# Leaving out TensorE's products of zeros between the layers of an eight-core hybrid network

### What is the reference?

```python
x = x + _L0_attn_a_ref(_layernorm(x), ...)   # state-space layer, 48 heads
x = x + _L0_ffn_ref(_layernorm(x), ...)      # 16 experts (top 4) and shared ones, 256 rows
x = x + _L0_attn_b_ref(_layernorm(x), ...)   # token shift and a decaying sum
x = x + _L0_ffn_ref(_layernorm(x), ...)
x = x + _L1_attn_a_ref(_layernorm(x), ...)   # linear attention with decay
x = x + _L1_ffn_ref(_layernorm(x), ...)      # 8 experts (top 2)
x = x + _L1_attn_b_ref(_layernorm(x))        # dilated attention in segments
x = x + _L1_ffn_ref(_layernorm(x), ...)

def _layernorm(x, axis=-1, eps=1e-05):
    m = jnp.mean(x, axis=axis, keepdims=True)
    v = jnp.var(x, axis=axis, keepdims=True)
    return (x - m) / jnp.sqrt(v + eps)

# _L0_attn_b_ref
x_cat = jnp.roll(x, -shift_len, axis=1)
x_shift = jnp.einsum('btd,ed->bte', x_cat, W_shift) * g + x * (1.0 - g)
x_norm = (x_shift - mu) * jax.lax.rsqrt(var + LN_EPS) * ln_gamma + ln_beta
wkv = jnp.exp(-u * jax.nn.sigmoid(x_norm @ W_key.T)) * (x_norm @ W_value.T)
# state = state * w + wkv_t over the rows; output = states @ W_output

# _L1_ffn_ref
logits = jnp.tanh(xt @ Wg1.T) @ Wg2.T        # top 2 of 8, softmax -> scores
h = jax.nn.silu(jnp.einsum('td,ehd->teh', xt, Wup) + bup)
down = jnp.einsum('teh,eoh->teo', h, Wdown) + bdown
out = jnp.einsum('te,teo->to', scores, down)
```

### Which lines change?

43 of the 89 products of `keep_warm` are left out: those behind the state-space layer (2), in the transposes ahead of `experts(0)` (3), behind it (6), in and around the token-shift layer (2, 5, 3, 4, 5, 2), behind `experts(1)` (1), in the linear attention (2), ahead of `own_experts(0)` (3 and 3) and ahead of `own_experts(1)` (2). The parameter `between` goes with them. The 10 at the start stay, and so do the 36 between the two own expert layers (12, 7, 4, 13). Nothing that reaches the output changes.

```diff
--- before.py
+++ after.py
@@ -1354,15 +1354,13 @@
                 for _ in range(n):
                     pe.matmul(bank, zerob[:, 0:P], zerob[:, :], start=True, stop=True)
 
-            def transpose_xn(layer, order=range(NT), between=0):
+            def transpose_xn(layer, order=range(NT)):
                 for i, t in enumerate(order):
                     pe.wait_ge(xn_ready, NT * layer + i + 1)
                     for k in range(KD):
                         to = PS[(2, 5)[t]][:, 0:P] if layer == 3 and k else PS[6 + t][:, k * P:k * P + P]
                         ins = pe.transpose(to, XN[:, t, k * P:k * P + P], ident)
                     ins.then_inc(xt_in_psum, 1)
-                    if i == 0:
-                        keep_warm(PS[3], between)
 
             def project(to, weights, moving):
 
@@ -1513,10 +1511,8 @@
 
                     pe.matmul(PS[7], zerob[:, 0:P], zerob[:, :], start=True, stop=False, skip_group_check=True)
             gated_transposed(STEPS - 1)
-            keep_warm(PS[0], 1)
             pe.wait_ge(residual_ready, 1)
             project_out(STEPS - 1)
-            keep_warm(PS[3], 1)
 
             def experts(f):
                 def router(t):
@@ -1594,17 +1590,15 @@
                 down(N2 - 2)
                 down(N2 - 1)
 
-            transpose_xn(1, between=3)
+            transpose_xn(1)
             experts(0)
-            keep_warm(PS[3], 6)
-
-            transpose_xn(2, between=2)
+
+            transpose_xn(2)
             pe.wait_ge(time_ready, 3)
             for i, t in enumerate((1, 0)):
                 pe.wait_ge(xt_ready, NT * 2 + i + 1)
                 project(PS[(0, 4)[t]][:, 0:D], lambda k: XT[:, k, (1 - t) * P:(1 - t) * P + P], lambda k: W3[:, k, 0:D]).then_inc(shift_in_psum, 1)
-            keep_warm(PS[3], 5)
-            transpose_xn(3, order=(1, 0), between=3)
+            transpose_xn(3, order=(1, 0))
 
             for i, t in enumerate((1, 0)):
                 pe.wait_ge(xt_ready, NT * 3 + i + 1)
@@ -1612,16 +1606,13 @@
                 project(kv_bank(t), lambda k: W3[:, k, D:D + P], lambda k: XT[:, k, t * P:t * P + P]).then_inc(kv_in_psum, 1)
             for t in range(NT):
                 pe.matmul(PS[(2, 4)[t]][:, 0:D], ident, X[:, t, :], start=True, stop=False)
-            keep_warm(PS[0], 4)
             for t in range(NT):
                 pe.wait_ge(states_ready, t + 1)
                 pe.matmul(PS[(2, 4)[t]][:, 0:D], ST[:, t * P:t * P + P], WO3[:, :], start=False, stop=True).then_inc(out3_in_psum, 1)
-            keep_warm(PS[3], 5)
-            transpose_xn(4, between=2)
+            transpose_xn(4)
             experts(1)
 
 
-            keep_warm(PS[0], 1)
             pe.wait_ge(residual_ready, NT * 4)
             for t in range(NT):
                 ins = pe.matmul(PS[3][:, 0:D], own_rows[t], X[:, t, :], start=t == 0, stop=t == NT - 1)
@@ -1691,7 +1682,6 @@
                 pe.matmul(result_bank(g), KVM[:, g, :], QE5[:, g * P:g * P + P], start=True, stop=False, skip_group_check=True)
             attend((0, 1))
             attend((2, 3))
-            keep_warm(PS[5], 2)
             pe.wait_ge(uo_ready, 1)
             pe.matmul(PS[3][:, 0:D], UO[:, P:2 * P], WO5[:, 1, :], start=True, stop=False)
             pe.wait_ge(osq_ready, 2)
@@ -1747,9 +1737,7 @@
 
             upward_bias(0)
             upward_bias(1)
-            keep_warm(PS[4], 3)
             transpose_own(6)
-            keep_warm(PS[7], 3)
             own_experts(0)
             keep_warm(PS[7], 12)
 
@@ -1776,7 +1764,6 @@
             ins.then_inc(av_in_psum, 1)
             keep_warm(PS[7], 13)
             transpose_own(8)
-            keep_warm(PS[7], 2)
             own_experts(1)
```

### What did one profiled run look like?

One profiled execution on the slowest core, in us unless ns is written; L12 is line 12 of the kernel. 1 busy time (PEld: TensorE's weight loads), 2 busy tenths in 40 slices (PEclk: granted clock), 3 DMA queues, 4 the chain that ended last, 5 costly groups with the idle time before them and its releaser, 6 DMA issues.

```text
span 298.9 us, 5556 instructions; the slowest of 8 cores (292.6 to 298.9 us)
## 1 busy us (share of the span) xinstructions
PE 276.0 (92%) x1800; PEld 230.7 (77%) x1808; DVE 219.3 (73%) x529; ACT 181.1 (61%) x499; POOL 203.2 (68%) x211
## 2 busy tenths in 40 slices
PE   6799999999999989878999996898999979999994
PEld 2687787878888868668999974498999957585573
DVE  3367988888898967849988886469999844446434
ACT  1389997979979693446987841367776503132122
POOL 3373799999999988378999888567999521103001
PEclk9599999999999999999988999999999989999999
DMA  6976398877665599057000000000000000000000
GB/s 102 252 263 190 73 298 228 225 299 263 212 244 180 108 318 348 2 159 299 3 0 3 1 2 0 1 0 2 2 1 3 0 0 2 0 2 0 0 0 21
DMA packets 11389, 30.71 MB, mean 103 GB/s; under 512 B 2240, under 2 KB 3424, under 8 KB 10976
## 3 DMA queue, kind: packets, MB, share of 16 engines
q1 hardware_dynamic: 11360, 30.35, 32.9%
HBM read 30.16 MB, written 0.18 MB: 102 GB/s over the span
## 4 chain that ended last, share of the span: by engine, by line
PE 39%; DVE 15%; issue 5%; ACT 4%; POOL 4%; DVEq 0%; POOLq 0%; ACTq 0%
PE BANKS L1555 5%; PE BANKS L1556 5%; PE BANKS L1557 5%; PE BANKS L1577 3%; PE BANKS L1578 3%; PE BANKS L1579 3%; PE BANKS L1715 2%; PE BANKS L1370 2%; POOL rstd L430 2%; PE BANKS L1355 2%; PE BANKS L1732 1%; ACT RBE L670 1%; DVE M L1047 1%; POOL RBE L550 1%; DVE XD L1147 1%
## 5 line engine op out<-in xcount | busy, mean ns | idle before, releaser
L539 POOL TENSOR_TENSOR UL<-WU,UH 128x512 fp32r<-128x512 f32 x40 | 51.8, 1294 | 11.7 <-ACT UH L785 9.5
L1555 PE MATMUL BANKS<-XH,UH 128*128 128x256 f32 x152 | 43.6, 287 | 0.0
L1556 PE MATMUL BANKS<-XL,UH 128*128 128x256 f32 x152 | 43.2, 284 | 0.0
L1557 PE MATMUL BANKS<-XH,UL 128*128 128x256 f32 x152 | 43.1, 284 | 0.0
L545 POOL TENSOR_TENSOR DL<-WD,DH 128x256 fp32r<-128x256 f32 x40 | 29.8, 745 | 1.4 <-ACT DH L790 1.4
L1557 PEld LDWEIGHTS BANKS<-XH,UL 128*128 128x128 f32 x152 | 29.5, 194 | 0.0
L1555 PEld LDWEIGHTS BANKS<-XH,UH 128*128 128x128 f32 x152 | 29.4, 193 | 0.0
L1556 PEld LDWEIGHTS BANKS<-XL,UH 128*128 128x128 f32 x152 | 29.4, 193 | 0.0
L670 ACT ACTIVATE RBE<-RBE,ncum 128x128 f32<-128x128 f32 x88 | 27.9, 394 | 0.0
L1167 DVE SCALAR_TENSOR_TENSOR X<-BANKS,CW,X 128x256 f32<-128x256 f32 x64 | 27.9, 474 | 0.0
L1493 PEld LDWEIGHTS BANKS<-XTOK,M 128*128 128x128 f32 x192 | 23.2, 192 | 2.0 <-issue 1.0
(11 more groups left out here) (301 smaller groups left out, 768.6 us busy)
## 6 DMA issues: line engine op xcount, KB each, us to landing
RBE<-cum_rows SPq DMA_DIRECT2D x11, 512.0 KB, 6.0
WU<-in_wu SPq DMA_DIRECT2D x10, 512.0 KB, 9.3
WX<-in_wx SPq DMA_DIRECT2D x6, 512.0 KB, 8.3
WZ<-in_wz SPq DMA_DIRECT2D x6, 512.0 KB, 7.9
WO<-in_wout SPq DMA_DIRECT2D x6, 512.0 KB, 9.1
WD<-in_wd SPq DMA_DIRECT2D x10, 256.0 KB, 9.4
H<-in_h SPq DMA_DIRECT2D x6, 256.0 KB, 8.6
WX<-in_w SPq DMA_DIRECT2D x1, 1024.0 KB, 6.9
```

Source lines behind the costliest of these rows:

```text
L539: pool.tensor_tensor(UL[:, n % RING, :], WU2[:, n % N2, :], UH[:, n % RING, :].bitcast(FP32), op=ALU.subtract).then_inc(ul_ready, 1)
L1555: pe.matmul(to, high, XH[:, k, :], start=k == 0, stop=False)
L1556: pe.matmul(to, high, XL[:, k, :], start=False, stop=False)
L1557: ins = pe.matmul(to, low, XH[:, k, :], start=False, stop=k == KD - 1)
```

### What were the times without the change?

| | before |
|---|---|
| time, median of 3 runs | 299.3 us (298.42 to 299.55) |
| profiled execution, its own time | 300.67 us |
| its span on the slowest core (core 0) | 298.9 us |
| spans of the cores | 292.6 (core 2) to 298.9 us |
| mean granted TensorE clock of the cores | 0.965 (core 7) to 1.000 (core 2) |
| busy: TensorE / VectorE / GpSimd / ScalarE | 276.0 / 219.3 / 203.2 / 181.1 us |
| chain that ended last: TensorE / VectorE / ScalarE / GpSimd | 39% / 15% / 4% / 4% |

### What did the forecast say?

A chain through VectorE, GpSimd, ScalarE and some TensorE pieces sets the time where the change acts; TensorE bounds the expert layers. 299.3 + 5.2 + 1.4 - 1.3 = 304.6 us; predicted 304.5, between 300.0 and 310.0.

### What happened to the run time?

Change in run time: +1.6%.

| | before | after |
|---|---|---|
| time, median of 4 runs each | 299.1 us (298.42 to 299.55) | 303.88 us (302.41 to 304.20) |
| ratio | | 1.016, 95% interval 1.0129 to 1.0192 |
| profiled execution, its own time | 300.67 us | 304.2 us |
| its span, slowest core | 298.9 us (core 0) | 302.4 us (core 3) |
| granted clock of the cores | 0.965 to 1.000 | 0.943 to 0.972 |

A forecast was written before the change was run, and what follows sets the result against it.

The forecast's parts named there:

- the lower clock follows stretches with little work for TensorE: Between the layers: after 2.19 of 4 us busy the clock was 0.57, an estimated 1.7 us of lost speed.
- the zeros were what kept the token-shift layer from thinning out: Stretches with zeros, 1.01 and 1.14 of 2 us busy, kept the full clock; without zeros they fall well below.
- experts(1) begins at the lower clock: Start of experts(1), behind the token-shift layer: begins at the lower clock, on the path, 1.7 us more, an estimate.
- experts(0), forecast at 1.7 us: Clock falls ahead of experts(0), which then begins at the lower clock, on the path: 1.7 us more, an estimate.
- the token-shift layer, forecast at 1.4 us: TensorE pieces on that layer's chain, among them 0.67 and 0.71 us, take up to twice as long: 1.4 us more.
- own_experts(0), forecast at 1.7 us: Clock falls ahead of own_experts(0), which then begins at the lower clock, on the path: 1.7 us more, an estimate.
- own_experts(1) loses nothing: Ahead of own_experts(1) the products of zeros that are kept hold the clock; no loss was counted there.
- 1.3 us saved by the zeros on the path: Two groups of three zeros show on the path, 0.65 us each; leaving them out saves 1.3 us.
- 5.2 us for three layers begun at the lower clock: experts(0), experts(1) and own_experts(0) each begin at the lower clock, on the path: 3 x 1.7 = 5.2 us, an estimate.
- The other side: Real work keeps the clock, or only the slowest core's existing loss remains: 298.0 us; within 0.5% 0.12, faster 0.13.

### Why was the prediction right on the time, and which of its terms were not?

- **The main cause.** The change makes the kernel slower, 299.1 to 303.88 us, because TensorE's clock falls to its lower level where the products of zeros had filled the waits of the chain between the layers. On the slowest core of the changed kernel the clock is 0.50 from 180 to 204 us, in the token-shift layer and into experts(1). With the 27 zeros of that layer put back alone the kernel took 299.76 us, 0.4% over before, and that layer again 17.9 us instead of 20.1 to 21.3; with every zero in its place but 43 of them cut from 512 to 64 columns it took 302.64 us.
- **Right: the lower clock follows stretches with little work for TensorE, and the zeros were what kept the token-shift layer from thinning out.** It does not follow each time: on the slowest core of the changed kernel 2.74 of 4 us were busy behind experts(1), and the next 4 us had the full clock. The Trainium skill says in "TensorE: Matmul & The Clock Gate", Part 1: "the default state is throttled, and activity releases the throttle", and that instructions are not counted; the trace agrees, with 0.50 in the thin stretch, 1.00 again in the dense work from 204 us, and with the zeros over 64 columns, as many instructions, that did not hold the token-shift layer.
- **Right in size: experts(1) begins at the lower clock, forecast at 1.7 us.** It measured 46.34 - 44.70 = 1.6 us on the slowest core. Its products start 0.21 us apart there, 0.12 at the full clock.
- **About right: experts(0), forecast at 1.7 us.** It measured 1.0 us on the slowest core, up to 46.62 - 44.78 = 1.8 on others; with its five zeros put back alone the kernel took 302.02 us. These zeros make the loss there rarer and don't rule it out: without them seven cores of eight lost the clock at the start of experts(0), with them alone put back one of eight, and with only the 11 zeros behind experts(1) left out four of eight.
- **Mis-sized: the token-shift layer, forecast at 1.4 us.** It measured 3.4 us on the slowest core, 2.2 to 3.4 over the eight. The forecast doubled two pieces of TensorE that stood on the chain of before, 0.67 and 0.71 us; they became 0.93 and 1.23. It left out what was not on that chain: the eight products of the shift ran beside 2.74 us of GpSimd, and at the lower clock they take 3.62 us instead of 1.89, outlast GpSimd, and hold up all that follows. From the norm ahead of the shift to the norm behind it the chain took 6.79 us instead of 4.19, 2.6 of the 3.4 us; the two pieces, the transposes and the other products add the rest.
- **Missed: own_experts(0), forecast at 1.7 us.** In the profile of the changed kernel it cost 9.84 - 8.21 = 1.6 us on one core, and nothing on the other seven, the slowest among them. The size is right where the clock falls, but it need not: with only the 11 zeros behind experts(1) left out three cores of eight lost it there, and with the token-shift zeros put back six of eight, with the same instructions in that stretch. Five kernels were profiled that lack the zeros there or have them over 64 columns. In three of them the token-shift layer had lost the clock, and in own_experts(0) it fell on one core each; in the two in which that layer had kept it, it fell on six and on three. What decides it on a core was not settled here. In "TensorE: Matmul & The Clock Gate", Part 1, the Trainium skill calls the number of products that run at the lower clock when a kernel starts "run-variable"; the traces show a spread of that kind between the layers, one core in eight against six in eight.
- **Right: own_experts(1) loses nothing, as the products of zeros that are kept ahead of it hold the clock.** It took 8.21 us on every core.
- **Missed: 1.3 us saved by the zeros on the path.** For the three ahead of own_experts(0), counted at 0.65 us, the saving was nil: the first product behind them starts 1.45 us after the transposes with them and without them, since ScalarE's copy takes as long. They stood on the chain of waits only because TensorE works in order. For the three in the token-shift layer no run shows the saving by itself, as the clock falls with them, but the trace of before leaves little of it: on core 2 VectorE finished the norm of the second tile at 181.97 us, and the transposes that need it began at 182.06 us, right behind the zeros. The chain of before also ran through two groups that the forecast did not count, 0.38 us in the linear attention and 0.43 us ahead of own_experts(1). They saved nothing either: without them the linear attention took 21.3 us as before, and from the first product of own_experts(0) to that of own_experts(1) it was 23.46 us before (core 2) and after (core 3).
- **The sum held by errors that cancel, which is luck.** Forecast were 304.5 us, from 5.2 us for three layers begun at the lower clock, 1.4 us and a saving of 1.3 us, so 5.3 us more; measured were 303.88 us, 4.8 us more. Too low were the token-shift layer, by 2.0 us, and the saving that did not come, by 1.3 us; too high were own_experts(0), by 1.7 us, and experts(0), by 0.7 us. The terms as measured, 1.0 + 3.4 + 1.6 = 6.0 us, are against cores of before that kept the clock. The forecast set its terms on top of a time of before whose slowest core, in the profile, had lost 22.96 - 21.30 = 1.7 us in the linear attention already, and that loss did not come again on the slowest core after. The other side, 298.0 us with the clock held by the real work alone, did not come.

### What carries over to other kernels?

Fillers in TensorE's idle time cost nothing here where they ended before the wait that they filled (256.80 us for the first product behind three of them, with and without), and a chain of waits that runs through such a filler does not make it a cost: look for what arrives just as it ends. Before taking work off TensorE, read the granted clock beside the busy time, and price what the lower level does to every product in the stretch, those beside the chain too, since at the lower level they can take the chain over. If a filler is trimmed, trim it where the layers behind it lose nothing, and look at all cores: the clock falls on some and not on others in the same program.

### What did the runs show of the hardware that had not been expected?

- **The lower clock can stay for over 20 us with TensorE shown as mostly busy.** On the slowest core of the changed kernel TensorE was busy for 2.49 to 3.51 of every 4 us from 180 to 200 us at a clock of 0.50 (on five of the eight cores it stayed so without a break for over 20 us, on three it came back in between); core 2 of before, which kept the clock, shows much the same busy time in the same layer at the full clock:

```profile
180.00:184.00 4.00, 3.07 (x18) 2.12 (x18) 1.98 (x6) 1.67 (x5) 3.39 (x5) 1.00 0.00 0
184.00:188.00 4.00, 3.50 (x16) 1.58 (x14) 2.57 (x8) 1.04 (x4) 0.95 (x3) 1.00 0.01 2
```

  Work at the lower clock takes longer and so looks busier, and the busy time can't tell the two apart; the clock's own column does.
- **The clock fell and stayed low though no idle time of TensorE in the layer was over 2.38 us.** On core 3 of the changed kernel the clock fell at 180 us, within an idle time of 2.38 us ahead of the transposes, and none of those after it in the layer was over 1.51 us:

```profile
180.37 0.69 PE L1362 MATMUL BANKS<-K,XN 128*128 128x128 f32 x2 [2.38 <-DVE XN L949]
...
187.33 0.69 PE L1362 MATMUL BANKS<-K,XN 128*128 128x128 f32 x2 [1.51 <-DVE XN L949]
```

- **Products of zeros can hold the clock.** Of the same number of instructions, those over 512 columns kept the token-shift layer at 17.9 us on every core, those over 64 did on none. In experts(0), with its five products of zeros ahead of it, cores lost the clock all the same, one or four of eight.
